# Routed experts in tiles of 512 and of 256 rows, in place of 39 tiles of 512

**Profiler page.** One profiled execution on the slowest core, in us unless ns is written; L12 is line 12 of the kernel. 1 busy time (PEld: TensorE's weight loads), 2 busy tenths in 40 slices (PEclk: granted clock), 3 DMA queues, 4 the chain that ended last, 5 costly groups with the idle time before them and its releaser, 6 DMA issues.

```text
span 889.5 us, 21772 instructions
## 1 busy us (share of the span) xinstructions
PE 808.1 (91%) x7005; PEld 548.3 (62%) x7005; DVE 648.2 (73%) x1767; ACT 652.4 (73%) x1185; POOL 555.9 (62%) x647
## 2 busy tenths in 40 slices
PE   4899999989999999999887659999999999999994
PEld 1345555545555555554455537888888888888673
DVE  6556668778687877866674646877877777777797
ACT  3377887877778778786695728988888888889530
POOL 7267566787878888777565733156566665657531
PEclk9899999999999999999997969999999999999997
DMA  4533543352222222221101124567677788891983
GB/s 121 163 119 106 166 143 126 98 162 76 60 76 74 58 83 79 62 67 45 33 20 58 45 103 169 212 231 268 239 258 246 251 278 269 303 296 44 241 239 106
DMA packets 101382, 128.84 MB, mean 145 GB/s; under 512 B 21143, under 2 KB 81367, under 8 KB 95255
## 3 DMA queue, kind: packets, MB, share of 16 engines
q1 hardware_dynamic: 92183, 108.04, 38.2%
q0 software_dynamic: 9088, 19.42, 6.2%
HBM read 78.79 MB, written 40.56 MB: 134 GB/s over the span
## 4 chain that ended last, share of the span: by engine, by line
PE 62%; issue 11%; DVE 9%; POOL 8%; ACT 8%; another core or an unknown queue 1%; SPq 0%; DMA 0%; ACTq 0%; DVEq 0%; POOLq 0%
PE bank L1296 8%; PE bank L1281 6%; ACT prob L734 5%; POOL y_scratch L1162 5%; PE bank L1378 4%; PE bank L1389 4%; PE bank L1387 4%; PE bank L1376 4%; PE bank L1377 4%; PE bank L1388 4%; PE bank L1301 3%; PE bank L1313 3%; PE bank L1274 3%; PE bank L1256 2%; PE bank L1252 2%
## 5 line engine op out<-in xcount | busy, mean ns | idle before, releaser
L734 ACT ACTIVATE prob<-bank,padb,sc 120x512 f32<-120x512 f32 x256 | 178.3, 777 | 75.4 <-PE bank L1301 66.4
L1162 POOL DMA_INDIRECT y_scratch<-yo,ti x156 | 156.5, 1003 | 122.0 <-DVE yo L1067 86.1
L1140 POOL TENSOR_SCALAR_AFFINE_SELECT prob<-prob 120x512 f32<-120x512 f32 x256 | 162.1, 637 | 83.8 <-ACT prob L734 78.5
L804 DVE TENSOR_REDUCE nm<-bank 128x4 f32<-128x480 f32 x256 | 150.2, 651 | 66.3 <-PE bank L1281 66.3
L1046 DVE TENSOR_TENSOR gl<-gf,gh 128x512 fp32r<-128x512 f32 x220 | 152.7, 696 | 57.5 <-ACT gh L780 44.3
L1155 POOL DMA_INDIRECT xs_scratch<-x2r,idx x128 | 127.2, 994 | 45.4 <-issue 32.9
L780 ACT ACTIVATE gh<-gf 128x512 fp32r<-128x512 f32 x220 | 138.5, 630 | 5.1
L1296 PE MATMUL bank<-qblk,kT 32*120 32x512 f32 x512 | 114.2, 653 | 0.1
L775 ACT ACTIVATE gf<-bank,wt 128x512 f32<-128x512 f32 x156 | 106.0, 679 | 0.2
L775 ACT ACTIVATE gf<-bank,shb 128x512 f32<-128x512 f32 x64 | 43.6, 682 | 42.3 <-DVE gl L1046 15.0
L1281 PE MATMUL bank<-kblk,qT 32*128 32x480 f32 x512 | 72.0, 628 | 0.2 <-DMA kblk<-kT 0.2
(11 more groups left out here) (194 smaller groups left out, 1668.5 us busy)
## 6 DMA issues: line engine op xcount, KB each, us to landing
wt<-w_scratch SPq DMA_DIRECT2D x39, 1032.0 KB
xt<-xs_scratch SPq DMA_DIRECT2D x39, 280.0 KB
w_scratch<-x2t SPq DMA_DIRECT2D x8, 1024.0 KB
wt<-y_scratch SPq DMA_DIRECT2D x28, 256.0 KB, 4.9
xs_scratch<-padc SPq DMA_DIRECT2D x15, 280.0 KB, 3.9
x<-in_x SPq DMA_DIRECT2D x16, 256.0 KB, 3.1
qblk<-qT SPq DMA_DIRECT2D x64, 64.0 KB
x_scratch<-x SPq DMA_DIRECT2D x16, 256.0 KB, 2.4
```

The lines of the kernel that those rows point to most:

```text
L734: e.activation(prob[u % NP][0:LK, :], banks[bi][0:LK, :], ACT.Exp, scale=sc[0:LK, 0:1], bias=padb[0:LK, t:t + 1]).then_inc(a_ex, 1)
L804: e.tensor_reduce(nm[:, g, i // 2, :], bk[:, 0:480].rearrange("p (j k) -> p j k", j=4), AX.X, ALU.max, negate=True).then_inc(v_mx, 1)
L1140: e.affine_select(out=pv, in_=pv, compare_op=ALU.is_ge, fill=0.0, base=0, pattern=[[0, 4], [1, 128]], channel_multiplier=-1).then_inc(p_cu ...
L1162: e.indirect_dma_start(y_dram, bass.IndirectOffsetOnAxis(ap=ti_[r % NWS][:, c:c + 1], axis=0), yo_[r % NYO][:, c, :], None).then_inc(d_y[r ...
```

**Timings so far.**

| | before |
|---|---|
| time, median of 3 runs | 897.23 us (895.93 to 897.29) |
| the profiled execution's own time | 891.26 us |
| span of its profile | 889.5 us |
| TensorE busy | 808.1 us (91%) |
| TensorE weight loads busy | 548.3 us (62%) |
| VectorE busy | 648.2 us (73%) |
| ScalarE busy | 652.4 us (73%) |
| GpSimd busy | 555.9 us (62%) |
| mean granted clock of TensorE | 0.968 |

**Reference program.**

```python
# x = x + attention(layernorm(x), ctx), then with xf = layernorm(x), 8192 tokens of 128:
scores = jax.nn.sigmoid(xf @ gate_w + bias)
top_scores, top_idx = jax.lax.top_k(scores, K)            # K = 2 of E = 8
top_scores = top_scores / (jnp.sum(top_scores, axis=-1, keepdims=True) + 1e-06)
w = jnp.zeros((T, E), dtype=xf.dtype).at[jnp.arange(T)[:, None], top_idx].add(top_scores)
up = jnp.einsum('th,ehi->tei', xf, up_w) + up_b           # 128 -> 512
hact = jax.nn.gelu(up, approximate=False)
eo = jnp.einsum('tei,eih->teh', hact, down_w) + down_b    # 512 -> 128
combined = jnp.einsum('teh,te->th', eo * 0.1, w)
shared = (jax.nn.gelu(xf @ sw_up + sb_up, approximate=False) @ sw_down + sb_down) * 0.1
out = (shared + combined).reshape(b, s, h)
out = out / (jnp.max(jnp.abs(out), axis=-1, keepdims=True) + 1e-06)
# x = x + out
```

**Change tried.** The 39 tiles become 32 tiles of 512 rows and 7 of 256, in the order of four full ones and a half one, eight times, without the last half. An expert's rows are rounded up to 256: its whole tiles of 512 are laid into the full places, its rest of 256 into a half place or, where full places are over, into one of those. A half tile makes the same instructions on 256 columns or on half the rows; it has 2 transposes in place of 4 on either side and 2 stores in place of 4. Its weights are loaded whole, as before. The stage `tiles` computes its table from 17 segments in place of 9, with 21 counted steps ahead of its end in place of 14, and its three large scratch tiles lie in other buffers; what it waits for changes accordingly. The other operations that depend on a tile's rows are cut in the same way as those shown.

```diff
 TOK = NB * LQ
-NT = 2 * TOK // T + NE - 1
+NFULL = 2 * TOK // T
+NHALF = NE - 1
+NT = NFULL + NHALF
+
+ROOMS = [q for h in range(NE) for q in [(h * NFULL // NE + j, False) for j in range(NFULL // NE)] + ([(h, True)] if h < NHALF else [])]
...
+PARTS = [GB // 2 if kind == "routed" and ROOMS[r][1] else GB for kind, r in TILES]
+RPARTS = PARTS[R0:R0 + NT]
...
-C_BASE, C_TAU, C_EO, C_REG, C_TOK, C_PAD, C_N = 274, 282, 322, 331, 340, 404, 408
+NV = 2 * NE + 1
+C_BASE, C_TAU, C_TAV, C_SUB, C_EO, C_REG, C_TOK, C_PAD, C_N = 274, 282, 322, 362, 402, 420, 438, 502, 506
...
-    c[:, C_TAU:C_TAU + NT] = np.arange(NT)
-    c[:, C_EO:C_EO + 9] = 128 * np.minimum(np.arange(9), 7)
-    c[:, C_REG:C_REG + 9] = REGION * np.arange(9)
+
+    c[:, C_TAU:C_TAU + NT] = [NFULL + q // 2 if half else q for q, half in ROOMS]
+    c[:, C_TAV:C_TAV + NT] = [NFULL + q if half else 0 for q, half in ROOMS]
+    c[:, C_SUB:C_SUB + NT] = [q / 2 if half and q % 2 else 1e6 for q, half in ROOMS]
+
+    c[:, C_EO:C_EO + NV] = 128 * np.append(np.tile(np.arange(NE), 2), NE - 1)
+    c[:, C_REG:C_REG + NV] = REGION * np.append(np.tile(np.arange(NE), 2), NE)
...
-        return end + TILE_FROM[EARLY] + 1.6 * (x - 4 * EARLY)
+        ti = min(int(x // 4), len(TILES))
+        rows = sum(PARTS[EARLY:ti]) + (x / 4 - ti) * (PARTS[ti] if ti < len(TILES) else GB)
+        return end + TILE_FROM[EARLY] + 1.6 * rows
...
-        ctj = sb("ctj", [1, NE], I32)
-        cA = sb("cA", [1, 4 + NE])
-        cB = sb("cB", [1, 4 + NE])
-        cum = sb("cum", [1, NE + 2])
-        val = sb("val", [1, NE + 1])
-        ge = xhat[0:1, :, :].rearrange("p b d -> p (b d)")[:, 0:NT * (NE + 2)].rearrange("p (t e) -> p t e", t=NT)
-        ohe = xT[0:1, 0:NT * (NE + 1)].rearrange("p (t e) -> p t e", t=NT)
-        pre = cx_[0][0:1, 0:NT * (NE + 1)].rearrange("p (t e) -> p t e", t=NT)
+        ctj = sb("ctj", [1, 2 * NE], I32)
+        cA, cB, cC = [sb(name, [1, 3 * NE]) for name in ("cA", "cB", "cC")]
+        cum = sb("cum", [1, NV + 1])
+        val = sb("val", [1, NV])
...
+
+        ge = kblk_[0][0:1, :, :, :].rearrange("p b j k -> p (b j k)")[:, 0:NT * (NV + 1)].rearrange("p (t e) -> p t e", t=NT)
+        ohe = kblk_[1][0:1, :, :, :].rearrange("p b j k -> p (b j k)")[:, 0:NT * NV].rearrange("p (t e) -> p t e", t=NT)
...
                     row = e.value_load(tab[0:1, r:r + 1], min_val=0, max_val=XROWS - T)
-                    e.dma_start(xt_[r % NXT][:, :, :], xs_dram[bass.ds(row, T)].rearrange("(p c) w -> p c w", c=4)).then_inc(d_t[r % NXT], 16)
+                    N = PARTS[n]
+                    e.dma_start(xt_[r % NXT][:, 0:N, :],
+                                xs_dram[bass.ds(row, LQ * N)].rearrange("(p c) w -> p c w", c=N)).then_inc(d_t[r % NXT], 16)
...
-                    e.activation(gh_[k % RG][:, :], gf_[k % 2][:, :], ACT.Copy).then_inc(a_hi, 1)
+                    w = LQ * PARTS[n]
+                    e.activation(gh_[k % RG][:, 0:w], gf_[k % 2][:, 0:w], ACT.Copy).then_inc(a_hi, 1)
...
 
                     rowrun = run_[(NPOR - 1) % 2]
                     e.wait_ge(v_pos, SCAN * NPOR)
-                    e.wait_ge(p_set, 9)
-                    e.wait_ge(m_Q, NG)
-                    e.wait_ge(m_V, NG)
+                    e.wait_ge(p_set, 10)
+                    e.wait_ge(m_B, 4 * NB)
                     e.tensor_tensor(cnt[:, :], rowrun[0:1, :], con[0:1, C_BASE:C_BASE + 8], ALU.subtract).then_inc(v_bar, 1)
                     e.wait_ge(v_bar, 1)
-                    e.tensor_scalar(cti[:, :], cnt[:, :], float(T - 1), None, ALU.add).then_inc(v_bar, 1)
+                    e.tensor_scalar(cti[:, :], cnt[:, :], float(T // 2 - 1), None, ALU.add).then_inc(v_bar, 1)
                     e.wait_ge(v_bar, 2)
-                    e.tensor_scalar(ctj[:, :], cti[:, :], 9, None, ALU.logical_shift_right).then_inc(v_bar, 1)
-                    e.wait_ge(v_bar, 3)
-                    e.tensor_copy(cA[:, 4:4 + NE], ctj[:, :]).then_inc(v_bar, 1)
-                    src, dst = cA, cB
-                    for s in range(2):
-                        e.wait_ge(v_bar, 4 + s)
-                        e.tensor_tensor(dst[:, 4:4 + NE], src[:, 4:4 + NE], src[:, 4 - 2 ** s:4 + NE - 2 ** s], ALU.add).then_inc(v_bar, 1)
-                        src, dst = dst, src
-                    e.wait_ge(v_bar, 6)
-                    e.tensor_tensor(cum[:, 1:1 + NE], cA[:, 4:4 + NE], cA[:, 0:NE], ALU.add).then_inc(v_bar, 1)
-                    e.wait_ge(v_bar, 7)
-                    e.tensor_tensor(ge[:, :, :], con[0:1, C_TAU:C_TAU + NT].unsqueeze(2).to_broadcast([1, NT, NE + 2]),
-                                    cum[:, :].unsqueeze(1).to_broadcast([1, NT, NE + 2]), ALU.is_ge).then_inc(v_bar, 1)
-                    e.scalar_tensor_tensor(out=val[:, :], in0=cum[:, 0:NE + 1], scalar=float(-T), in1=con[0:1, C_REG:C_REG + 9],
+                    e.tensor_scalar(ctj[:, 0:NE], cti[:, :], 9, None, ALU.logical_shift_right).then_inc(v_bar, 1)
+                    e.tensor_scalar(ctj[:, NE:2 * NE], cti[:, :], 8, 1, ALU.logical_shift_right, ALU.bitwise_and).then_inc(v_bar, 1)
+                    e.wait_ge(v_bar, 4)
+                    e.tensor_copy(cA[:, NE:3 * NE], ctj[:, :]).then_inc(v_bar, 1)
+                    src = cA
+                    for s, dst in enumerate((cB, cC, cB)):
+                        e.wait_ge(v_bar, 5 + s)
+                        e.tensor_tensor(dst[:, NE:3 * NE], src[:, NE:3 * NE], src[:, NE - 2 ** s:3 * NE - 2 ** s], ALU.add).then_inc(v_bar, 1)
+                        src = dst
+                    e.wait_ge(v_bar, 8)
+                    e.tensor_tensor(cum[:, 1:NV], cB[:, NE:3 * NE], cB[:, 0:2 * NE], ALU.add).then_inc(v_bar, 1)
+
+                    e.tensor_scalar(over[:, :], cB[:, 2 * NE - 1:2 * NE], float(NFULL), float(NFULL), ALU.max, ALU.subtract).then_inc(v_bar, 1)
+                    e.wait_ge(v_bar, 10)
+                    e.scalar_tensor_tensor(out=tau[:, :], in0=con[0:1, C_TAV:C_TAV + NT], scalar=over[:, :], in1=con[0:1, C_TAU:C_TAU + NT],
+                                           op0=ALU.subtract, op1=ALU.max).then_inc(v_bar, 1)
+                    e.tensor_scalar(sub[:, :], con[0:1, C_SUB:C_SUB + NT], over[:, :], float(T // 2), ALU.is_lt, ALU.mult).then_inc(v_bar, 1)
+                    e.scalar_tensor_tensor(out=val[:, :], in0=cum[:, 0:NV], scalar=float(-T), in1=con[0:1, C_REG:C_REG + NV],
                                            op0=ALU.mult, op1=ALU.add).then_inc(v_bar, 1)
-                    e.wait_ge(v_bar, 9)
-                    e.tensor_tensor(ohe[:, :, :], ge[:, :, 0:NE + 1], ge[:, :, 1:NE + 2], ALU.subtract).then_inc(v_bar, 1)
-                    e.wait_ge(v_bar, 10)
-                    e.tensor_tensor(pre[:, :, :], ohe[:, :, :], val[:, :].unsqueeze(1).to_broadcast([1, NT, NE + 1]), ALU.mult).then_inc(v_bar, 1)
-                    e.wait_ge(v_bar, 11)
+                    e.wait_ge(v_bar, 13)
+                    e.tensor_tensor(ge[:, :, :], tau[:, :].unsqueeze(2).to_broadcast([1, NT, NV + 1]),
+                                    cum[:, :].unsqueeze(1).to_broadcast([1, NT, NV + 1]), ALU.is_ge).then_inc(v_bar, 1)
+
+                    e.scalar_tensor_tensor(out=val[:, NE:2 * NE], in0=cA[:, NE:2 * NE], scalar=float(T), in1=val[:, NE:2 * NE],
+                                           op0=ALU.mult, op1=ALU.add).then_inc(v_bar, 1)
+                    e.scalar_tensor_tensor(out=sub[:, :], in0=tau[:, :], scalar=float(T), in1=sub[:, :], op0=ALU.mult,
+                                           op1=ALU.add).then_inc(v_bar, 1)
+                    e.wait_ge(v_bar, 16)
+                    e.tensor_tensor(ohe[:, :, :], ge[:, :, 0:NV], ge[:, :, 1:NV + 1], ALU.subtract).then_inc(v_bar, 1)
+                    e.wait_ge(v_bar, 17)
+                    e.tensor_tensor(pre[:, :, :], ohe[:, :, :], val[:, :].unsqueeze(1).to_broadcast([1, NT, NV]), ALU.mult).then_inc(v_bar, 1)
+                    e.wait_ge(v_bar, 18)
                     e.tensor_reduce(rowf[:, :], pre[:, :, :], AX.X, ALU.add).then_inc(v_bar, 1)
-                    e.wait_ge(v_bar, 12)
-                    e.scalar_tensor_tensor(out=tab[:, 0:NT], in0=con[0:1, C_TAU:C_TAU + NT], scalar=float(T), in1=rowf[:, :],
-                                           op0=ALU.mult, op1=ALU.add).then_inc(v_tab, 1)
-                    e.tensor_tensor(pre[:, :, :], ohe[:, :, :], con[0:1, C_EO:C_EO + 9].unsqueeze(1).to_broadcast([1, NT, NE + 1]),
+                    e.wait_ge(v_bar, 19)
+                    e.tensor_tensor(tab[:, 0:NT], sub[:, :], rowf[:, :], ALU.add).then_inc(v_tab, 1)
+                    e.tensor_tensor(pre[:, :, :], ohe[:, :, :], con[0:1, C_EO:C_EO + NV].unsqueeze(1).to_broadcast([1, NT, NV]),
                                     ALU.mult).then_inc(v_bar, 1)
-                    e.wait_ge(v_bar, 13)
+                    e.wait_ge(v_bar, 20)
                     e.wait_ge(v_tab, 1)
```

(63 more changed lines are left out.)

15 lines of the change are left out of this document (10 added, 5 removed).

**Predicted.** TensorE was taken to bound the routed tiles. 22 us saved, less 2 for neighbours and 3 for the table stage, is 17 us: 897.2 becomes 880 us, range 872 to 889 us.

**Outcome.** Run time went up by 4.0%.

The changed kernel takes 931.19 us (median of 9 runs, 927.66 to 935.98); beside it the kernel before took 895.86 us (median of 10 runs, 893.76 to 899.23). The ratio is 1.0396, with a 95% interval of 1.0371 to 1.042: 4% slower, where 880 us was forecast. The profiled execution of the changed kernel spans 934.6 us, that of the kernel before 889.5 us; these 45 us are more than the change, as the first took 936.33 us and the second 891.26 us, each beyond all the timed runs of its kernel.

What follows compares the result with a forecast made beforehand.

Steps and rivals of the forecast that it cites:

- seven half tiles save 22 us: Routed tiles on TensorE: a full tile takes 6.4 us, a half one 3.3 us, 3.1 us less; seven save 22 us.
- their neighbours take back 2 us: Full tile's `up` beside a half tile's `down`: ScalarE, with 5.5 us of work per full tile, has less room; 2 us lost.
- the longer table stage 3 us: Stage `tiles`: six operations nearly double in size, some 0.35 us each, and seven small ones are added; 3 us, all on path.
- off the path: Routed tiles' memory traffic: the two stores less and the smaller row loads of a half tile were given no effect on time.
- the columns alone: Routed tiles: matmul step follows the columns, 0.23 us at 512 and about 0.12 us at 256; 3.1 us less per half tile.
- the other case considered: Routed matmuls wait for each 0.19 us weight load: a half tile saves 1.4 us, seven 10 us, 890 us; no separate chance.
- The strongest way to slower: Half tiles held at old pace by whole weight loads save nothing; table stage adds 3 us, 900 us; slower had chance 0.03.

Runs made afterwards that it cites:

- the nearly harmless case: Kernel before, with each weight load issued only after VectorE made the previous tile's scales, 0.50 us into a tile's first store: 895.96 us beside 896.08 us.

**Why the prediction missed.**

The forecast was 880 us, 872 to 889, with 0.03 for slower: seven half tiles save 22 us, their neighbours take back 2 us and the longer table stage 3 us. The time was 931.2 us, against 895.9 us before.

**Main cause.** The half tiles move a weight load into a run of GpSimd's indirect stores, and there TensorE's semaphore updates arrive up to 5.2 us late. In each of six groups of four full tiles and a half one, SyncE's load of 1 MB of weights is issued 0.33 to 0.45 us into a store, with more stores ahead and behind; ScalarE then stands for 4.4 to 4.5 us before a gelu (`gf`) whose matmuls have long ended, TensorE is idle for 5.1 to 5.2 us, and does its first 5.8 us of work after that at half its clock. With two stores in every five tiles held for a moment, so that the load goes out in a pause as it did before the change, the changed kernel took 887.5 us in place of 931.2, with all its half tiles: 44 us. Conversely, in the kernel before, without any half tile, holding one store of each tile until just behind the load brought 926.4 us in place of 893.7 (one run each). By the trace a group lasts 37.8 us with the stall and 30.67 us without it; six times 7.1 is 43 us. Of one stall's 7.1 us, 5.11 - 0.46 = 4.7 us is idle time, and 5.8 us of work at half clock (612.95 to 618.8) is another 2.9 us, 7.6 together.

The late updates can be counted in the traces, between 580 and 800 us. Here an update is late when the last instruction that makes such an update ended over 0.15 us ahead of it; the figure is then at least how late it is. The stage is that from the first routed tile's scaled result to the last one's.

| kernel | stage, us | TensorE's updates that are late | latest, at least |
|---|---|---|---|
| before | 244.3 | 0 of 274 | |
| changed | 278.2 | 63 of 261 | 3.4 us |
| changed, two stores in five tiles held | 234.5 | 23 of 279 | 1.3 us |
| before, weight loads 0.50 us into a tile's first store | 248.4 | 31 of 245 | 0.7 us |
| the same weight loads, 152 of the 156 stores left out | 244.2 | 0 of 339 | |
| before, one store of each tile held, next store in most tiles 0.67 us behind the load | 246.2 | 6 of 276 | 1.6 us |
| before, one store of each tile held, next store in most tiles 0.46 us behind the load | 255.2 | 50 of 304 | 1.4 us |
| before, one store of each tile held, next store in most tiles 0.13 us behind the load | 275.5 | 78 of 256 | 1.4 us |

No update of ScalarE or VectorE is late in any of them. Without the stores none of TensorE's is either, and none is where the stores stand as they did before the change.

**The step that failed.** The sum set off the stores as "off the path": fewer of them, so no cost. It asked what they cost, and not when they would run. That they lie off the path was right in the old order (with nearly all of them left out, the routed stage of the kernel before stayed at 244.2 us). But the results of the full tile ahead of a half one follow those of the tile before after 5.18 us, and that tile's four stores need 5.26 us; GpSimd's pause, in which every weight load had been issued, closes. That could have been estimated from the trace of the kernel before: its four stores and the gap behind them take 5.2 us of every 6.45 us (599.85 to 604.73 us and 0.30 us), and 3.1 us taken out over two tiles' distances leaves 4.9 us of each (measured without the stall: 5.18 and 5.98 us).

**A term that was mis-sized.** For the half tiles' neighbours the sum took 2 us in all. Without the stall a group of four full tiles and a half one lasts 30.67 us, 1.6 us less than five full tiles (32.3 us), where the columns alone would give 3.1 us. So the neighbours take back about 1.45 us for a half tile, 10 us for seven: TensorE waits 0.71 us ahead of one set of transposes and 0.46 us ahead of the half tile's own. For the first the trace shows why: the result to be transposed (`ye`, 601.37) is taken up 0.85 us after its matmuls ended, as VectorE first makes another block's `gl` (the low part of a gelu's result), for which it had waited 0.72 us on ScalarE. With this term the sum is 22 - 10 - 3 = 9 us; the kernel without the stall gained 8.6 us. As the 10 us come from that kernel's own trace, this checks that the sum is complete to within some us, and is no second forecast: by the trace its routed stage is 9.8 us shorter than before.

**What held.** A 256-column matmul steps 0.11 to 0.12 us behind the one before, as taken; the other case considered, 890 us because each weight load of 0.19 us paces a matmul, did not happen, and that the time without the stall is near 890 has the other reason above. The operations of the table stage took 2.9 us more, on the path, where 3 was said.

**The strongest way to slower** was named as half tiles held at the old pace by their whole weight loads, 900 us. The changed kernel was slower for a reason close by, but not that one: the DMA share fell from 0.78 to 0.63, and with the stores held for a moment the same loads were in time for a group of 30.67 us. It was the meeting of load and stores, and it cost more than the old pace: 37.8 us for a group where five full tiles took 32.3 us.

**The clock.** The profile shows a granted clock of 1.00 until TensorE had stood idle for 4.1 us (612.0), then 0.50, the 1.2 GHz level, for 6.8 us, 5.85 us of them with work; with the two stores held, idle times of 0.46 and 0.71 us left it at 1.00. This is what the Trainium skill, page "TensorE: Matmul & The Clock Gate", section "HAM oscillation — how this bites in real kernels", describes: a long wait between two bursts of matmuls puts the clock back to half, and the next burst starts cold, each time anew. The trace agrees, six times over. It makes up 2.9 us of the 7.6 us reckoned above for a stall.

**What the DMA engines do meanwhile.** Packets by queue, in the kernel before, for the 3.3 us behind a weight load and the 3 us after that (packets, MB, share of the 16 engines); q0 carries GpSimd's stores, q1 SyncE's loads:

```profile
q1 hardware_dynamic: 133, 1.03, 93.1%
...
y_scratch<-yo,ti POOLq DMA_INDIRECT x3
```

```profile
q1 hardware_dynamic: 147, 0.29, 25.5%
q0 software_dynamic: 127, 0.26, 24.1%
```

Three stores were issued in the first stretch and not one of their packets ran; 127 of q0 ran in the second. Without a load about, a store's packets start 1.6 us behind its issue (the scatter at 491.00, packets from 492.64). In the changed kernel it is the same (603.6 to 606.4 us: 90 packets of q1, none of q0, three stores at work), and with two stores held too (601.2 to 604.2 us: 113 and none). The Trainium skill, page "DMA: Bandwidth & Descriptors", section "Issuing engines are not separate DMA queues", has DMAs of all issuing engines run on the same 16 engines and interleave. That they share the 16 engines fits; in these windows they did not interleave, and there the measurement decides: stores pile up behind a weight load. As they do so in the kernel before and with the stores held as well, where nothing stalls, this pile alone is not the cause.

**What stays open.** That the timing of stores against weight loads makes the updates late is shown both ways. By which path a store or its pile holds up updates of TensorE and SyncE is not. One condition alone does not describe it: in the kernel before, loads issued 0.50 us into the first store of a tile cost 4.1 us for all 35 together, while 0.33 us into a store that has others ahead and behind cost 7 us each; and loads issued in a pause, 0.13 us ahead of a store, cost 31.2 us together. Nor does the number of stores that start behind the load: three in the 3.7 us that its transfer takes in the nearly harmless case (589.32, 590.72, 591.97 behind the load at 588.56), and three in the changed kernel (603.98, 605.25, 606.61 behind 603.05). No run varied one of these alone. Each of the kernels made from the kernel before was timed once.

**What to carry to other kernels.**

Before a change that shortens one step of a regular pipeline, lay the DMA issues of all engines beside each other for one period, at the new distances between tiles, and ask which pauses close: an engine far from the critical path, here GpSimd at 58% busy, can cost more by when it issues than by what it issues. If a wait ends with "remote" or "unknown queue" and its producer had long been done, look at which DMAs were issued at the time, and try a hold of one of them; two lines were worth 44 us here. And take from a shortened tile only what the slower neighbours leave of it, by period and not by columns: 1.6 us of 3.1 here.

**What the runs showed of the hardware.**

- Semaphore updates of TensorE were held up by up to 5.2 us (605.07 to 610.31) where a weight load of SyncE and GpSimd's indirect stores met, and SyncE's own instructions came 0.7 us apart; TensorE's updates then came in a burst within 0.26 us (610.31 to 610.57), and ScalarE's and VectorE's were not delayed. With the stores left out none was late.
- During a 1 MB load by SyncE, no packet of GpSimd's indirect stores ran (0 against 133 packets in 3.3 us), though three had been issued.
- The distance from a load to the next store, in most tiles 0.13, 0.46 or 0.67 us, went with a routed stage of 275.5, 255.2 or 246.2 us (244.3 us untouched; one run each).
- 128x128 weight loads shown as 0.19 us long let matmuls of 256 columns start every 0.11 to 0.12 us.
